# Scan products with 112 weight columns in place of 128

**Profiler page.** One profiled execution on the slowest core, in us unless ns is written; L12 is line 12 of the kernel. 1 busy time (PEld: TensorE's weight loads), 2 busy tenths in 40 slices (PEclk: granted clock), 3 DMA queues, 4 the chain that ended last, 5 costly groups with the idle time before them and its releaser, 6 DMA issues.

```text
span 408.0 us, 13559 instructions; the slowest of 8 cores (404.7 to 408.0 us)
## 1 busy us (share of the span) xinstructions
PE 362.9 (89%) x5058; PEld 336.3 (82%) x5058; DVE 279.3 (68%) x1281; ACT 195.4 (48%) x571; POOL 198.5 (49%) x415
## 2 busy tenths in 40 slices
PE   3579997569999998489999999499999989999996
PEld 3569993569899995378899998299999979999995
DVE  5856855797775648734566656767777766778775
ACT  3667536767755555535775555384124441111110
POOL 7111210245776666052655556355555545555774
PEclk9989999699999999599999999779999997999999
DMA  5878860252222000062222100000000000000011
GB/s 139 223 144 177 154 200 2 46 133 64 68 51 62 18 1 2 0 150 57 61 58 58 31 2 2 1 3 4 3 6 4 3 5 2 6 4 4 27 29 33
DMA packets 15604, 20.77 MB, mean 51 GB/s; under 512 B 8857, under 2 KB 9897, under 8 KB 15506
## 3 DMA queue, kind: packets, MB, share of 16 engines
q1 hardware_dynamic: 13376, 14.20, 14.9%
q0 software_dynamic: 1792, 5.35, 5.4%
q10 hardware_dynamic: 370, 0.35, 0.4%
HBM read 7.51 MB, written 0.79 MB: 20 GB/s over the span
## 4 chain that ended last, share of the span: by engine, by line
PE 73%; DVE 11%; DMA 6%; issue 3%; ACT 3%; POOL 3%; SPq 0%; DVEq 0%; POOLq 0%
PE bank L887 18%; PE bank L793 14%; PE bank L911 9%; PE bank L819 8%; PE bank L722 7%; PE bank L800 4%; PE bank L930 3%; DMA taps<-xh 3%; PE bank L828 3%; PE bank L846 2%; DMA x_rows<-in_x 2%; POOL below L642 2%; PE bank L682 2%; DMA taps_c<-taps 1%; PE bank L838 1%
## 5 line engine op out<-in xcount | busy, mean ns | idle before, releaser
L887 PE MATMUL bank<-fronts,w_part 112*128 112x32 bf16 x2280 | 116.5, 182 | 4.0 <-DVE fronts L1562 1.7
L642 POOL TENSOR_TENSOR below<-fronts 112x64 f32<-112x64 f32 x258 | 75.3, 292 | 64.0 <-DVE fronts L1591 55.4
L887 PEld LDWEIGHTS bank<-fronts,w_part 112*128 112x128 bf16 x2280 | 90.8, 98 | 7.4 <-issue 1.7
L911 PE MATMUL bank<-fronts,w_part 112*128 112x64 bf16 x1149 | 81.4, 199 | 0.0
L1591 DVE TENSOR_TENSOR fronts<-bank,below 112x32 f32<-112x32 f32 x508 | 75.8, 188 | 2.6 <-PE bank L887 2.1
L793 PE MATMUL bank<-w_conv,taps 128*128 128x288 f32 x504 | 77.1, 298 | 0.1
L793 PEld LDWEIGHTS bank<-w_conv,taps 128*128 128x128 f32 x504 | 70.4, 188 | 1.1 <-issue 0.6
L911 PEld LDWEIGHTS bank<-fronts,w_part 112*128 112x128 bf16 x1149 | 58.8, 99 | 0.0
L556 POOL TENSOR_TENSOR qk_lo<-qk_now,qk_hi 128x384 fp32r<-128x384 f32 x30 | 32.1, 1073 | 46.9 <-ACT v_ring L1096 39.7
L1092 ACT CAST qk_hi<-bank 128x192 fp32r<-128x192 f32 x60 | 20.2, 336 | 41.8 <-PE bank L800 36.1
L819 PE MATMUL bank<-qk_hi,dft 128*128 128x384 f32 (+1 forms) x128 | 34.7, 336 | 0.0
(11 more groups left out here) (196 smaller groups left out, 661.2 us busy)
## 6 DMA issues: line engine op xcount, KB each, us to landing
taps<-xm SPq DMA_DIRECT2D x19, 160.0 KB, 2.6
taps<-xh SPq DMA_DIRECT2D x31, 80.0 KB, 2.8
taps<-xm SPq DMA_DIRECT2D x21, 63.0 KB, 3.3
taps_c<-taps SPq DMA_DIRECT2D x30, 40.0 KB, 2.0
taps_c<-taps SPq DMA_DIRECT2D x30, 36.0 KB, 2.0
raw<-in_raw_small SPq DMA_DIRECT2D x1, 720.0 KB, 6.5
raw<-in_taps SPq DMA_DIRECT2D x1, 720.0 KB, 9.5
raw<-in_raw_small POOLq DMA_DIRECT2D x1, 720.0 KB, 7.4
```

Of the source, the lines that this page charges most:

```text
L642: pool.tensor_tensor(below[0:SPAN, s % BELOWS, at:, :], fronts[0:SPAN, s, at:2, 1:1 + U], upper(s, at, 2 - at)[:, :, 1:1 + U], ALU.subtrac ...
L887: mm = pe.matmul(out, w_part[part][0:SPAN, 3 * way + du, :], front[:, :, du:du + U], start=first and du == 0, stop=last and du == 2, skip_ ...
L911: pe.matmul(rest_out(m, part, len(piece)), w_part[order][0:SPAN, 3 * rest_way(run_, m, part) + du, :], front[:, :, du:du + U], start=order ...
```

**Timings so far.**

| | before |
|---|---|
| time, median of 3 | 410.74 us (409.54 to 411.62) |
| time of the profiled execution | 409.87 us |
| its span, slowest core | 408.0 us (all cores 404.7 to 408.0) |
| granted TensorE clock, mean per core | 0.949 to 0.958 |
| busy share of PE, weight loads, DVE, ACT, POOL | 89%, 82%, 68%, 48%, 49% |
| share of the chain of waits on PE | 73% |
| products of the scan: L887, L911, L930, L919 | 2280, 1149, 195, 20 |
| stretch of the scan | about 263 to 407 us |

**Reference program.**

```python
def step(w, b):
    def f(carry, inp):
        nxt = inp + _conv1d(carry, w, b)      # 48 -> 48 channels, 5 taps, bias
        return (nxt, nxt)
    return f
d0 = xs[0]
_, d_rest = jax.lax.scan(step(down_w, down_b), d0, xs[1:])
D = jnp.concatenate([d0[None], d_rest], 0)
seq = jnp.concatenate([D[Hh - 3::-1], D[Hh - 1:Hh]], 0)
u0 = D[Hh - 1]
_, u_rest = jax.lax.scan(step(down_w, down_b), u0, seq)
U = jnp.concatenate([u0[None], u_rest], 0)[::-1]
...
_, r_rest = jax.lax.scan(step(right_w, right_b), r0, ws[1:])
_, l_rest = jax.lax.scan(step(left_w, left_b), l0, R[Ww - 2::-1])
```

**Change tried.** Every product of the scan reads 112 weight columns (0:SPAN) of its tile and writes 112 PSUM partitions. The tiles, their contents in columns 0 to 111, the order of the work, and what VectorE, ScalarE and GpSimd compute stay the same.

```diff
             def product(out, part, way, front, first, last):
                 for du in range(3):
-                    mm = pe.matmul(out, w_part[part][0:SPAN, 3 * way + du, :], front[:, :, du:du + U],
+                    mm = pe.matmul(out, w_part[part][0:SPAN, 3 * way + du, 0:SPAN], front[:, :, du:du + U],
                                    start=first and du == 0, stop=last and du == 2, skip_group_check=True)
...
-                return ps[:, at:at + n * U].rearrange("p (n u) -> p n u", u=U)
+                return ps[0:SPAN, at:at + n * U].rearrange("p (n u) -> p n u", u=U)
...
-                        pe.matmul(rest_out(m, part, len(piece)), w_part[order][0:SPAN, 3 * rest_way(run_, m, part) + du, :], front[:, :, du:du + U],
+                        pe.matmul(rest_out(m, part, len(piece)), w_part[order][0:SPAN, 3 * rest_way(run_, m, part) + du, 0:SPAN], front[:, :, du:du + U],
                                   start=order == 1 and n == 0 and du == 0, stop=False, skip_group_check=True)
...
-                    pe.matmul(rest_out(m, part), one_part[0:SPAN, :], upper(source_of(run_, n) + LAG * part, part)[:, :, 1:1 + U],
+                    pe.matmul(rest_out(m, part), one_part[0:SPAN, 0:SPAN], upper(source_of(run_, n) + LAG * part, part)[:, :, 1:1 + U],
                               start=False, stop=False, skip_group_check=True)
...
-                mm = pe.matmul(ps_sum[i % 2][:, 0:k * U].rearrange("p (n u) -> p n u", u=U), one_part[0:SPAN, :], upper(first + LAG * part, part, k, step=1)[:, :, 1:1 + U],
+                mm = pe.matmul(ps_sum[i % 2][0:SPAN, 0:k * U].rearrange("p (n u) -> p n u", u=U), one_part[0:SPAN, 0:SPAN], upper(first + LAG * part, part, k, step=1)[:, :, 1:1 + U],
                                start=(part == 0), stop=(part == PARTS - 1))
...
-                        product(ps_lead[:, 0:U].rearrange("p (n u) -> p n u", u=U), 0, way_of(run_, s + 1), upper(s, 0), True, True).then_inc(lead_done, 1)
+                        product(ps_lead[0:SPAN, 0:U].rearrange("p (n u) -> p n u", u=U), 0, way_of(run_, s + 1), upper(s, 0), True, True).then_inc(lead_done, 1)
```

More of the change, by code:

```diff
@@ L1180, in _ @@
                 act.wait_ge(sum_done, i + 1)
-                src = ps_sum[i % 2][:, 0:k * U].rearrange("p (n u) -> p n u", u=U)
+                src = ps_sum[i % 2][0:SPAN, 0:k * U].rearrange("p (n u) -> p n u", u=U)
                 if first <= SWEEP:
@@ L1606, in first_column @@
                 first, k = batches(0)[LAST_TURN]
-                src = ps_sum[LAST_TURN % 2][:, 0:k * U].rearrange("p (n u) -> p n u", u=U)
+                src = ps_sum[LAST_TURN % 2][0:SPAN, 0:k * U].rearrange("p (n u) -> p n u", u=U)
                 rows = [src[:, LAST - parity - first, :] for parity in range(2)]
```

**Forecast.** The prediction took the scan to be bound by TensorE's chain of products, paced by weight loads: 55 ns more on each of 3,644 products is 200 us, taking 411 to about 610 us, range 450 to 645 us.

**Effect.** Slower: a run takes 50.0% more time than it did.

| | before | after |
|---|---|---|
| time, median of 6 runs | 410.63 us | 615.43 us |
| ratio | | 1.500 (1.496 to 1.504) |
| span, slowest core | 408.0 us | 613.6 us |
| granted TensorE clock, mean per core | 0.949 to 0.958 | 0.691 to 0.698 |
| share of the chain of waits on PE | 73% | 84% |

The kernel is 204.8 us slower. One of its six runs took 633.6 us, with the cores of one die 20 us longer at a lower granted clock; the ratio leaves it out. These are the groups of the page after that answer to the earlier trace rows; the columns are as there.

What follows compares the result with a forecast made beforehand.

Steps and rivals of the forecast that it cites:

- The scan is bound by TensorE, and by loads and not by moving columns: Last 145 us: products follow without pause at 35 ns each; L887 moves 32 columns, L911 64, at one price.
- its 35 ns a product: Scan before the change: nine L887 products in 0.32 us, six of L911 in 0.21 us, put down to loading 128 columns.
- The loads of 128 columns are fast, and with 112 that is lost: Scan loads: 3.7 columns a nanosecond in some wide mode, expected to need the full 128 columns; chance of slower 0.82.
- The forecast's 2.4 GHz at a clock of 1.0: TensorE in the scan: granted clock 1.0 taken as 2.4 GHz, so 128 columns in 35 ns exceed one a cycle.
- A slow load costs 47 to 96 ns, and 90 was taken as the likeliest: 3,644 scan products: 12 to 61 ns added each, 44 to 222 us in all; likeliest 55 ns each, 200 us.
- the 80 ns for products of 192 columns: Stretch with float32 loads: what its products should need, while loads of 128 float32 columns start 110 ns apart.
- The lower bound of 47 ns: Scan loads: price of a slow load if its 112 columns go one a cycle; 12 ns added a product.
- The way to the other side: Scan: wide load kept, time follows columns, 4 ns back a product, 15 us in all, 396 us; chance of faster 0.08.
- The other, that nothing moves: Scan: 35 ns is the engine's price for issuing a pair, so time stays; chance of within 0.5% 0.10.

**Why the prediction was right in its number and wrong in two steps.**

The forecast was 610 us, in a range of 450 to 645 us; 615.4 us was measured.

**The main cause.** A load became dearer and the granted clock fell. Before the change a load of 128 bfloat16 columns fitted into the 27 ns of a single product at a clock of 0.50. With 112 columns all 3,644 products of the scan lost this fast load: at 0.50 the single products and those made ahead, with 32 and 64 moving columns, took 92.6 ns each on the mean, and 64 columns more behind the single ones cost nothing (614.3 us), so there the load set the pace. It went by its columns, 1.2 a nanosecond at 0.50 (112 in 92.6 ns, 127 in 105.3 ns); at 1.00 the 112 took 50 ns. And in the changed kernel the clock stayed at 0.50 through the whole scan. So a product went from 36.4 to 92.6 ns, and 56.2 ns times 3,644 is about the 205 us that were measured (410.6 to 615.4 us). How much one column does was shown by loading 127 in place of 128: 663.1 us in one run, at 105 ns a product. When the forecast was made, no run showed what width the fast load needs; that it would be lost was the author's expectation.

**The scan is bound by TensorE, and by loads and not by moving columns.** Right for the path: the chain ran from product to product before and after. For the changed kernel the loads are shown to be the limit, since moving three times as many columns in the single products cost nothing (614.3 us). For the kernel before, the forecast put its 35 ns a product down to the load, since 32 and 64 moving columns had one price. Its own trace speaks against that: in a stretch at a clock of 0.50, nine single products took 0.24 us and six of those made ahead 0.32 us, 27 and 53 ns each, 1.2 moving columns a nanosecond for both. The same load of 128 columns fitted into those 27 ns, so at half the clock it cost less than 35. What the 35 ns at a clock of 1.00 are stays open; the sum does not need it.

**The loads of 128 columns are fast, and with 112 that is lost.** Right for the widths that were run: at a clock of 0.50 a single product with 128 columns took 27 ns; with 127 a product took 105.3 ns and with 112 it took 92.6. The forecast's 2.4 GHz at a clock of 1.0 can be read from the trace before only as an estimate, twice the 1.2 moving columns a nanosecond at 0.50 (32 in 27 ns, 64 in 53). At 0.50 the 128 columns of a load in 27 ns are 4.7 a nanosecond, four times what the moving side took.

**A slow load costs 47 to 96 ns, and 90 was taken as the likeliest.** The size fitted (92.6 ns measured), but the reason failed. The prediction reckoned with a clock of 1.0 throughout and drew the 90 ns from float32 loads, whose starts lie 110 ns apart for 128 columns at a clock of 1.0; no run shows what sets those 110 ns. Nor does one show the 80 ns for products of 192 columns beside them, which rest on the same 2.4 a nanosecond: at a clock of 1.00 products of 288 columns took 133 ns each (before, chain at 120 us: nine of L793 in 1.20 us), where that gives 120, and products of 128 took 63.5 ns (315 in 20 us), where it gives 53. A bfloat16 load of 112 columns does not cost 90 ns at full clock. With narrow loads in only one step of eight, the clock stayed at 1.00 around most of them, and nine narrow products took 0.45 us, 50 ns each, where their wide neighbours took 0.32 us. The lower bound of 47 ns was close to the 50 ns measured at 1.00; at 0.50 it was 92.6 ns, nearly double.

**Nothing was said of the clock.** This is the step that was missing, and it makes up most of the loss. An estimate from these numbers, taking all narrow products to cost what the single ones did: at a clock of 1.00 the change would have cost 50 less 36 ns on 3,644 products, about 50 us; the other 155 us are what the half clock does to such a load, 92.6 in place of 50 ns. The kernel with wide loads hardly feels it on the mean: before the change a product took 38.8 ns at 0.50 (103 in 4 us) and 36.4 ns at 1.00. Why the clock stayed low is shown in part. Narrow loads don't hold it down by themselves: with 128 moving columns behind every narrow load it rose to 1.00 and came back again after the one pause in the scan, and the kernel took 509.9 us, 105 us less than with 32 and 64 moving columns; the same kernel with wide loads took 508.2 us. But with 96 moving columns behind the single products alone, and the others as they were, it stayed at 0.50, against what I expected of that run. So the load's width alone does not decide it and the moving columns behind it count, and these runs don't say how it is judged. By the same estimate, had the clock come back in the changed kernel, it would have ended near 460 us, 150 us from the predicted 610 and just inside the range. That the number came so close is luck, two errors that cancelled: a load priced at nearly twice its cost at full clock, and a clock that was taken for full and was half.

**The way to the other side**, a fast load kept at 112 columns, 31 ns in place of 35 and 396 us in all, fell: each product took 92.6 ns. The other, that nothing moves because 35 ns is the price of issuing a pair, fell too; whether the 35 ns at full clock are such a price stays open.

**What to carry to other kernels.**

Where products move as few columns as these (32 and 64), keep bfloat16 weights at exactly 128 columns, padded if need be: here the 16 unread columns bought the fast load, and with one column fewer than 128 a product took 105 ns in place of 36, at a clock of 0.50 in place of 1.00. Before pricing a TensorE stage that starts after a pause, ask whether it will still get the granted clock back; here the half clock is, by the estimate above, 155 of the 205 us. Behind 128 moving columns, at 63.5 ns a product, the narrow load was hidden (509.9 us with 112 weight columns, 508.2 us with 128), so there the width made no difference.

**What was not expected of the hardware.**

- A kernel that does more is faster: moving each product's columns again, to 128, took the changed kernel from 615.4 to 509.9 us, since the granted clock went from 0.50 to 1.00.
- A product with 128 moving columns cost 63.5 ns at a clock of 1.00, with narrow and with wide loads, where twice the 1.2 columns a nanosecond of the clock of 0.50 would give 53. These runs don't show what the 10 ns are.
- The single products, with 32 moving columns and wide loads, are faster at the half clock. This is the kernel before, in the chain (start us, us, what) and in the view of stretches, where the granted clock is 0.50:

```profile
338.01 0.32 PE bank L911 x6
338.33 0.24 PE bank L887 x9
```

```profile
338.00:339.00 1.00, 1.00 (x31) 1.00 (x29) 0.63 (x6) 0.00 (x0) 0.47 (x2) 0.50 0.00 0
```

At 1.00 it has 0.21 and 0.32 us in their place: the products with 64 moving columns fall from 53 to 35 ns, those with 32 rise from 27 to 35 ns. With narrow loads in the products made ahead alone, the nine wide single products took 0.24 us at 0.50 too. Since there are twice as many single products, the mean falls only from 38.8 to 36.4 ns.
